# Causal attention of a four-layer forward pass: the jobs of a head pair placed at six points of its step, the masks made in three pieces, and the last batch's output projection summed head pair by head pair in the score banks

## What was changed

Each job gets one of six places in the step: v behind the first score fill, k behind the second, the first xT behind the third and fourth turned parts, q behind the third fill (or between the fifth and sixth turned parts when an xT takes its place), and y at the end of the step. The masks of the next batch are made in three pieces in steps 3, 4 and 5. The last batch's output is no longer four y jobs. For each head pair m a function `last(m)` adds that pair's product with Wo to four sums in the first halves of the score banks 0 to 3, in steps 32 to 35, and VectorE adds the four sums to X at the end.

```diff
@@ -3078,3 +3078,3 @@
     banked = []
-    for i in range(-1, N + 7):
+    for i in range(-1, N + 4):
         if 0 <= i + 1 < N:
@@ -3087,3 +3087,3 @@
             banked.append((i, ("q", i + 1)))
-        if i >= M + 3 and (i - 3) % M < QT and (i - 3) // M <= B:
+        if i >= M + 3 and (i - 3) % M < QT and (i - 3) // M < B:
             banked.append((i, ("y", (i - 3) // M - 1, (i - 3) % M)))
@@ -3092,2 +3092,13 @@
     at = {j: n for n, j in enumerate(jobs)}
+    place = {"v": 0, "k": 1, "y": 5}
+    for i in range(-1, N + 4):
+        now = [j for j in jobs if step_of[j] == i]
+        turning = [j for j in now if j[0] == "xT"]
+        for j in now:
+            if j[0] == "xT":
+                place[j] = 2 + j[2]
+            elif j[0] == "q":
+                place[j] = 4 if turning else 3
+            else:
+                place[j] = place[j[0]]
     by_act = lambda j: j[0] in ("k", "q") or j[0] == "xT" and j[2] == 0
@@ -3118,2 +3129,3 @@
                                    "job_taken_by_act", "job_taken_by_dve"))
+        last_s, added_s = sem(pre + "last_full"), sem(pre + "last_added")
         scores = [[PS[:, 0, :], PS[:, 1, :]], [PS[:, 2, :], PS[:, 3, :]]]
@@ -3121,2 +3133,4 @@
         O, JOB = PS[:, 6, :], PS[:, 7, :]
+        LAST = [PS[:, q, 0:D] for q in range(QT)]
+        LAST_AT = {(N, 0): (0, 1), (N, 1): (2, 3), (N, 2): (4,), (N + 1, 1): (5,), (N + 2, 1): (6,), (N + 3, 0): (7,)}
         passed = K["passed"]
@@ -3257,5 +3271,20 @@
 
-                for i in range(-1, N + 7):
+                def last(m):
+                    if m == 0:
+                        pe.wait_ge(s_read, 3 * N)
+                    pe.wait_ge(a_s, (B - 1) * M + m + 1)
+                    for q in range(QT):
+                        mm = pe.matmul(LAST[q], aT[:, ((B - 1) * M + m) % AT, q * P:(q + 1) * P], wo[:, m, :],
+                                       start=(m == 0), stop=(m == M - 1), skip_group_check=True)
+                        if m == M - 1:
+                            mm.then_inc(last_s, 1)
+
+                for i in range(-1, N + 4):
                     now = [j for j in jobs if step_of[j] == i]
-                    slots = [now[0:1], now[1:2], now[2:]] if len(now) <= 3 else [now[0:1], now[1:3], now[3:]]
+
+                    def placed(n):
+                        for j in now:
+                            if place[j] == n:
+                                job(j)
+
                     for f in range(3):
@@ -3263,4 +3292,5 @@
                             score(i, f)
-                        for j in slots[f]:
-                            job(j)
+                        placed((0, 1, 3)[f])
+                        for m in LAST_AT.get((i, f), ()):
+                            last(m)
                         if f and 0 <= i - 3 < N:
@@ -3269,3 +3299,11 @@
                             turn(i - 2, 2 * f)
+                            if f == 2:
+                                placed(4)
                             turn(i - 2, 2 * f + 1)
+                        elif f == 2:
+                            placed(4)
+                        if f == 1:
+                            placed(2)
+                        if f == 2:
+                            placed(5)
 
@@ -3301,4 +3339,6 @@
                 act.activation(std[:], mv[:, :, 1], ACT.Sqrt, bias=eps[:]).then_inc(std_s, 1)
-                for i in range(-1, N + 7):
+                for i in range(-1, N + 4):
                     now = [j for j in jobs if step_of[j] == i and by_act(j)]
+                    late = [j for j in now if place[j] == 4]
+                    now = [j for j in now if place[j] < 4]
                     if 0 <= i - 1 < N:
@@ -3319,2 +3359,4 @@
                         turned(i - 2, 4)
+                    for j in late:
+                        take(j)
 
@@ -3340,12 +3382,15 @@
 
-                def masks(b):
-                    dve.wait_ge(pad_s, 16 * b + 16)
-                    dve.wait_ge(made, 2)
-                    do(dve.tensor_scalar(keep[:], keep_i[:], 0.0, None, ALU.not_equal))
-                    do(dve.tensor_tensor(vis[:], causal[:], keep[:, None, :].broadcast_to([P, QT, S]), ALU.mult))
-                    do(dve.tensor_reduce(seen[:], vis[:], AX.X, ALU.max))
-                    do(dve.reciprocal(valid[:, b % 2, :], seen[:]))
-                    do(dve.tensor_tensor(valid[:, b % 2, :], valid[:, b % 2, :], seen[:], ALU.mult))
-                    dve.tensor_scalar(bias[:, b % 2, :, :], vis[:], BIG, -BIG, ALU.mult, ALU.add).then_inc(bias_s, 1)
-                    dve.wait_ge(bias_s, b + 1)
+                def masks(b, part):
+                    if part == 0:
+                        dve.wait_ge(pad_s, 16 * b + 16)
+                        dve.wait_ge(made, 2)
+                        do(dve.tensor_scalar(keep[:], keep_i[:], 0.0, None, ALU.not_equal))
+                        do(dve.tensor_tensor(vis[:], causal[:], keep[:, None, :].broadcast_to([P, QT, S]), ALU.mult))
+                    elif part == 1:
+                        do(dve.tensor_reduce(seen[:], vis[:], AX.X, ALU.max))
+                    else:
+                        do(dve.reciprocal(valid[:, b % 2, :], seen[:]))
+                        do(dve.tensor_tensor(valid[:, b % 2, :], valid[:, b % 2, :], seen[:], ALU.mult))
+                        dve.tensor_scalar(bias[:, b % 2, :, :], vis[:], BIG, -BIG, ALU.mult, ALU.add).then_inc(bias_s, 1)
+                        dve.wait_ge(bias_s, b + 1)
 
@@ -3401,4 +3446,10 @@
 
-                for i in range(-1, N + 7):
+                for i in range(-1, N + 3):
                     now = [j for j in jobs if step_of[j] == i and not by_act(j)]
+
+                    def placed(n):
+                        for j in now:
+                            if place[j] == n:
+                                take(j)
+
                     if i == -1:
@@ -3406,3 +3457,4 @@
                             take(j)
-                        masks(0)
+                        for part in range(3):
+                            masks(0, part)
                         continue
@@ -3410,4 +3462,3 @@
                         largest(i, 0)
-                    for j in now[:1]:
-                        take(j)
+                    placed(0)
                     if 0 <= i - 2 < N:
@@ -3422,4 +3473,3 @@
                         largest(i, 2)
-                    for j in now[1:]:
-                        take(j)
+                    placed(3)
                     if 0 <= i - 3 < N:
@@ -3428,4 +3478,10 @@
                         turned(i - 2, 5)
-                    if i % M == 3 and i // M + 1 < B:
-                        masks(i // M + 1)
+                    placed(5)
+                    if 3 <= i % M < 6 and i // M + 1 < B:
+                        masks(i // M + 1, i % M - 3)
+                for q in range(QT):
+                    dve.wait_ge(last_s, q + 1)
+                    x = X[:, (B - 1) * QT + q, :]
+                    dve.tensor_tensor(x, x, LAST[q], ALU.add).then_inc(added_s, 1)
+                dve.wait_ge(added_s, QT)
                 dve.wait_ge(pv_free, sum(not by_act(j) for j in jobs))
```

## The program it belongs to

```python
def _L3_xattn_ref(query, key, value, pad_mask, Wq, Wk, Wv, Wo):
    N_HEADS, EMB_DIM, K_DIM, V_DIM = (16, 256, 64, 64)
    batch, Lq, _ = query.shape
    Lk = key.shape[1]
    q = (query @ Wq).reshape(batch, Lq, N_HEADS, K_DIM)
    k = (key @ Wk).reshape(batch, Lk, N_HEADS, K_DIM)
    v = (value @ Wv).reshape(batch, Lk, N_HEADS, V_DIM)
    logits = jnp.einsum('bqhd,bkhd->bhqk', q, k) / np.sqrt(K_DIM).astype(np.float32)
    causal = jnp.tril(jnp.ones((Lq, Lk), dtype=bool))
    logits = jnp.where(causal[None, None], logits, -jnp.inf)
    keep = (pad_mask != 0)[:, None, None, :]
    logits = jnp.where(keep, logits, -jnp.inf)
    probs = jax.nn.softmax(logits, axis=-1)
    attn = jnp.einsum('bhqk,bkhd->bqhd', probs, v).reshape(batch, Lq, N_HEADS * V_DIM)
    return attn @ Wo
...
x = x + _L3_xattn_ref(_layernorm(x, axis=-1), ctx_1024, ctx_1024, mask_BxS2_if1, L3_xattn_Wq, ...)
x = x + _L3_ffn_ref(_layernorm(x, axis=-1), ...)
return x
```

## Where the time went without the edit

| stretch of the profiled execution | what the trace shows |
|---|---|
| whole span | TensorE busy 88%, VectorE 48%, ScalarE 36%, GpSimd 27% |
| 2360 to 2420 us, plain steps | TensorE busy 60.0 of 60 us, clock 1.00; one step is 13.51 us |
| 2480 to 2520 us, steps with a y job | TensorE busy 37.16 of 40 us, clock 1.00 |
| 2335 to 2345, 2460 to 2470, 2595 to 2605 us, behind the masks of each batch | clock 0.59, 0.86, 0.83 |
| one y job | 16 matmuls, 3.72 us |
| masks of one batch on VectorE | 0.48, 1.29, 2.29, 0.18, 0.16 and 0.69 us, in the order of the code |
| 2802.38 us | GpSimd ends its last scaling |

### Profiler output for the unedited kernel

How to read it: one execution, slowest core, us unless ns; L and a number is a source line. 1 busy time by engine, 2 the same in 40 slices (tenths; PEclk the granted TensorE clock), 3 DMA queues, 4 the chain that set the end, 5 groups by cost and what they waited for, 6 DMA issues and landing times. The chain is left out here.

```text
span 3199.2 us, 42971 instructions
## 1 busy us (share of the span) xinstructions
PE 2817.8 (88%) x14983; PEld 1670.8 (52%) x15036; DVE 1530.8 (48%) x3810; ACT 1142.6 (36%) x2197; POOL 851.7 (27%) x732
## 2 busy tenths in 40 slices
PE   8999868999995999869999999459799989869997
PEld 5555322333334999723333333348445555559997
DVE  4222477877863111277777775541555544441111
ACT  1121413545662333114444445312344434323331
POOL 2000013223002333321122100123355546522332
PEclk9999988999996999879999999669899999979998
DMA  3000033333402999642222220612200000029997
GB/s 117 0 1 1 8 77 68 58 66 64 66 9 88 340 325 318 185 95 61 46 54 44 54 35 7 240 43 33 89 4 4 1 1 1 1 74 340 315 318 217
DMA packets 226227, 309.44 MB, mean 97 GB/s; under 512 B 33060, under 2 KB 176444, under 8 KB 226012
## 3 DMA queue, kind: packets, MB, share of 16 engines
q1 hardware_dynamic: 205516, 273.12, 30.1%
q0 software_dynamic: 20496, 33.57, 4.5%
HBM read 259.10 MB, written 46.66 MB: 96 GB/s over the span
## 5 line engine op out<-in xcount | busy, mean ns | idle before, releaser
L1366 DVE CUSTOM_DVE_ANT_0 PS<-PS,L2a_biasq 128x512 f32<-128x512 f32 x512 | 346.2, 712 | 123.3 <-PE PS L1174 123.0
L1295 ACT ACTIVATE L2a_ex<-PS 128x1024 f32<-128x1024 f32 x256 | 261.3, 1024 | 318.3 <-PE PS L1230 312.8
L1369 DVE TENSOR_REDUCE L1a_mx<-PS 128x1 f32<-128x512 f32 x512 | 326.3, 684 | 55.0 <-PE PS L1174 51.7
L1295 ACT ACTIVATE L1a_ex<-PS 128x1024 f32<-128x1024 f32 x256 | 254.4, 1023 | 235.6 <-PE PS L1227 234.7
L3163 POOL TENSOR_SCALAR L3a_sm<-L3a_sm,L3a_rs 128x128 f32<-128x128 f32 (+3 forms) x256 | 272.4, 1084 | 242.2 <-DVE L3a_rs L3374 237.1
L1227 PE MATMUL PS<-L2a_qst,L2a_kst 99*128 99x512 bf16 x512 | 199.2, 389 | 6.9 <-DMA L2a_qst<-L2a_nT 3.7
L1174 PE MATMUL PS<-L1a_kst,L1a_qst 96*128 96x512 bf16 x512 | 185.8, 399 | 13.8 <-DMA L1a_qst<-L1a_q_parts 12.4
L1174 PE MATMUL PS<-L2a_kst,L2a_qst 96*128 96x512 bf16 x512 | 183.6, 399 | 8.5 <-DVE L2a_mx L1366 6.1
L1230 PE MATMUL PS<-L2a_biask,identb 128*128 128x512 bf16 x459 | 177.4, 387 | 0.0
L1901 ACT ACTIVATE L1f_hT<-PS,L1f_b 128x128 f32<-128x128 f32 x312 | 89.0, 368 | 220.8 <-PE PS L1859 220.8
L1901 ACT ACTIVATE L3f_hT<-PS,L3f_b 128x128 f32<-128x128 f32 x312 | 89.0, 368 | 191.0 <-PE PS L1859 190.9
(11 more groups left out here) (576 smaller groups left out, 4850.6 us busy)
## 6 DMA issues: line engine op xcount, KB each, us to landing
L1f_w<-in_L_ffn_w_dram SPq DMA_DIRECT2D x78, 1024.0 KB, 8.0
L3f_w<-in_L_ffn_expert_w_dram SPq DMA_DIRECT2D x78, 1024.0 KB, 7.9
L1a_kst<-L1a_k_parts SPq DMA_DIRECT2D x96, 128.0 KB, 4.5
L2a_kst<-L2a_k_parts SPq DMA_DIRECT2D x96, 128.0 KB, 4.2
L2f_w<-in_L_ffn_fc1s_dram SPq DMA_DIRECT2D x8, 1024.0 KB
L2f_w<-in_L_ffn_fc2s_dram SPq DMA_DIRECT2D x8, 1024.0 KB
L1a_k_parts<-L1a_parts SPq DMA_DIRECT2D x8, 768.0 KB, 3.5
L1a_qst<-L1a_q_parts SPq DMA_DIRECT2D x96, 64.0 KB, 5.2
```

The lines of the kernel that those rows point to most:

```text
L1295: act.activation(ex[:, n % NE, :], scores[w % 2], ACT.Exp, scale=scale).then_inc(s_exp, 1)
L1366: ins = dve.tensor_tensor_reduce(o, o, biasq[:, q, half * 512:(half + 1) * 512], 1.0, -3e38, ALU.add, ALU.max, mx[:, q, h, half:half + 1])
L1369: ins = dve.reduce_max(mx[:, q, h, half:half + 1], o, AX.X)
```

## Forecast, written ahead of the run

TensorE, busy without a gap, was taken as the bound; 15.5 + 8 + 6 + 4 + 14 = 47.5 us saved, taken as 46 for small new waits, gave 3166 us, range 3150 to 3184.

## On the chip

The kernel now needs 1.7% less time.

The changed kernel takes 3155.1 us (median of five executions, 3153.15 to 3156.98). The kernel before, timed beside it, takes 3207.89 us (3198.68 to 3212.64). The ratio is 0.9833 with a 95% interval of 0.9816 to 0.9851, so the change is worth about 53 us. The profiled execution took 3153.15 us, its span is 3151.4 us.

The account below looks back on a forecast made before the run.

Parts of the forecast that it names:

- two terms together: Attention stage: 15.5 us back from waits in steps with a y job, 4 us from those around turning x.
- Steps with a y job: TensorE's waits for ScalarE's copies on the one JOB bank, 6.7 + 8.8 us, all come back: 15.5 us.
- One statement of the prediction: In steps with a y job, k and q, and q and y, stand back to back on the one JOB bank.
- Masks: Late v copy behind VectorE's mask block: 8 of 11.0 us of k waits back; 6 us more from the clock.
- 6 us of clock: Slow clock behind the mask stall, one k job 3.33 instead of 1.98 us: costs about 7 us, 6 counted.
- The danger that it named: VectorE takes y before mask pieces and next scores; nine stalls cost 44 us against 18, time 3224 us; slower 0.01.
- Turning of x: q's wait for the xT copy, 2.9 us, and xT jobs' some 4 us on ScalarE: 4 of 7 us back.
- Tail: Stage end: four y jobs give way to one pair's matmuls and four additions; 15 us saved less 1, 14 us.
- the 1 us charged: Steps 32 to 34: seven pairs' 6.5 us of matmuls, against 5.4 us of waits for GpSimd, cost 1 us.
- The prediction's step that GpSimd ends the chain there: Steps 32 to 34: GpSimd's scaling ends the chain, so the added 6.5 us of matmuls is charged only 1 us.

## Looking back

### Why the prediction was right, and where its terms were off

The prediction was 3166 us in a range of 3150 to 3184, forecast as faster; 3155.1 us was measured. The direction and the range held. The terms summed to 47.5 us, and the stage got 48.6 us shorter between the two traces. That the sum came this close is in part luck: the new places of the jobs gave 25.2 us where two terms together had 19.5, the tail gave 8.4 us where 14 had been forecast, and the two errors nearly cancelled.

**Main cause.** In its steady part TensorE has no idle time to hide a wait in: 13.51 us busy out of 13.51 in a plain step, before and after. The change took waits out of its queue, and with them the drops of the clock behind the longest ones. With the old places of the jobs put back alone, the kernel took 3181.73 us and the stage's steps were 25.2 us longer than in the changed kernel. With the masks made in one block again, it took 3167.86 us and the steps were 13.1 us longer. With the last batch's output in four separate jobs again, it took 3164.88 us, and the tail was 8.7 us longer. These three sum to 47.0 us of the 48.6. The other 1.6 us is not attributed; the steps behind the masks differ by more than that between two executions of the kernel before.

**Steps with a y job: right mechanism, size too small.** The forecast was 15.5 us, the sum of the listed waits (6.7 us of q on the copy of k, 8.8 us of y on the copy of q). Some 14.0 us of it belong to the ten such steps in which no x is turned. With the old places put back alone, eight of them take 18.72 us again instead of 16.97, and the other two, which stand behind a second mask piece, 19.42 instead of 17.54: 17.8 us in all. The listed idle time, 0.68 + 0.74 = 1.42 us a step, is not the whole loss. Measured from start to start, q began 2.66 us behind k before, and now products begin 1.91 us behind k (0.75 us). y began 1.87 us behind the third score fill, of which only 1.06 us is the usual spacing (0.81 us). The rest is closer spacing around y: what follows y starts 3.54 us behind it instead of 3.65, and y starts 0.72 us behind the last turned parts of the step, where the next step's scores stood at 0.81 before. These sum to 1.76 us, against 1.75 measured.

**One statement of the prediction was wrong: q and y did not stand back to back.** Between them stood products, two turned parts and a score fill, 4.4 us from q's end to y's start. y waited all the same, because ScalarE copied q only at 2444.96 us, 3.8 us behind the end of its matmuls. ScalarE first waited 4.21 us for a turned part that TensorE made behind q, and then did two exponentials. The Trainium skill, "TensorE: Matmul & The Clock Gate", section "Architectural detail: the array is 16× 32×32, not 1× 128×128", says that ScalarE and VectorE serve their queues strictly in order. This trace agrees for ScalarE: q was ready at 2441.21 us, and ScalarE stood idle until 2443.38 us for the turned part ahead of it in its queue. With q alone put right behind k, and y left at the end of the step, a y step took 17.71 us: 0.74 us for the pair k and q, and 1.01 us for y's place.

**Masks: right in the waits, the clock's part varies.** The forecast was 8 us of waits and 6 us of clock. With the masks in one block again the k jobs waited 10.5 us for v instead of 1.6, 8.9 us more, and the steps took 4.2 us more than that, 13.1 us in all. The clock's part can also be read from TensorE's busy time in the three steps behind the masks, where the work is the same. It was 51.6 us in the changed kernel, 52.3 with the old places (masks in pieces, clock 1.00 in all three), and 56.0 with the masks in one block. In two executions of the kernel before it was 59.2 and 63.2. So the low clock cost some 4 us in one execution and some 7 and 11 us in two others; the forecast's 6 us lies among these, and one execution would not have shown the size. What remains of the masks' cost is 0.65 us of wait in one step behind a first piece, and 0.19, 0.57 and 0.57 us in the steps behind the second pieces, 2.0 us where the prediction kept 3. The danger that it named, that VectorE now takes y ahead of a mask piece and of the next scores, is real but small. In the step without a y job VectorE began the second piece 0.07 us behind the start of the next scores, in a step with one 0.45 us behind it, and the loss is 0.19 against 0.57 us. With the old places of the jobs these three steps lost 0.70 us each.

**Turning of x: right mechanism, size a little too small.** The forecast was 4 us. With the old places put back alone, the step that turns x and has no y job took 1.66 us more, and the two that have both took 2.60 us more each, 6.9 us together. The prediction had 5.5 us for these three steps: 4 us around xT and 1.5 us of y's waits. If each of the three owes 1.66 us to the places of xT and q, that is an estimate of 5.0 us; how the 2.60 us divide is not shown.

**Tail: wrong by 5.6 us, a term mis-sized by a factor of two.** The prediction took 0.93 us for one head pair's product with Wo. Four jobs of 3.72 us hold the work of eight pairs, so a pair takes 14.9 / 8 = 1.86 us, and the trace after shows 1.89 us. Thus 13 us of matmuls moved into the last steps, not 6.5, against 5.4 us of waits for GpSimd. The forecast gain was 14 us; 8.4 us came. The end behind the last copy of products did shrink as foreseen, from 18.1 to 3.7 us. The last copy itself moved from 27.7 to 33.9 us behind the last pair's first scores, which gives back 6.1 of these 14.5 us. With 13 us of work and 5.4 us of waits for GpSimd one would count 7.6 us; of the 1.5 us less, a 0.70 us wait for VectorE in the last step that is gone as well explains a part, and measured from start to start the moved matmuls took 12.7 us, a little less than the 13. When the products of seven pairs were left out, the tail took 31.8 us instead of 37.5, so the moved work costs 5.7 us there and not the 1 us charged. The same profile shows TensorE waiting 2.01 us for GpSimd again; in the changed kernel no such wait is listed. The prediction's step that GpSimd ends the chain there therefore fails for the changed kernel: TensorE has enough work not to wait for it.

**The 53 us of the medians against 48.6 us in the traces.** The time measured is 11 us under the forecast of 3166. Of these, 4.2 us come from the starting point: the forecast counted from 3212.11 us, and beside the changed kernel the kernel before took 3207.89. The other 6.8 us are the gain of 52.8 us against 46. The traced execution of the kernel before was one of its shorter ones, 3200.96 us. A second traced one took 3209.97 us; of its 9.0 us more, 3.7 us lie in the three steps behind the masks, at clocks of 0.80, 0.88 and 0.82 instead of 0.80, 0.94 and 0.94, and 4.3 us ahead of the stage. Against this one the stage after is 52.4 us shorter. So in these two the change also took away a part that varies. It is not the whole spread: with the old places put back alone and the masks in pieces, executions still ran from 3176.84 to 3189.09 us. Where that, and the 4.3 us ahead of the stage, come from was not looked into.

### What to carry to other kernels

Where TensorE is never idle, place the small jobs that share one PSUM bank so that each one's copy is done before the next comes, and count what stands ahead of that copy in the copying engine's queue. Value such a move by the distance between starts with and without the wait, not by the listed idle time alone (1.75 us against 1.42 us here). When work is moved into a tail, compare its whole time with the waits that are really there: 13 us into 5.4 us of waits gave back 6.1 us of the 14.5 us saved behind it.

### What the runs showed of the hardware that was not expected

The same stall does not always cost the same clock. In steps 12 and 20 of three profiles (two of the kernel before, one with the masks in one block) TensorE stood idle for 3.36 to 3.50 us and then did the same k job in 1.99, 3.22, 3.27, 3.33, 3.58 or 3.78 us, where 1.98 us is the time at clock 1.00 and 3.78 us nearly twice that. TensorE had been busy up to the stall in every case. The 1.99 and the 3.27 us both stand behind a wait of 3.36 us in one and the same execution. In steps 12 and 20 of the two profiles of the kernel before, the idle time ahead of the k job is the same 3.49 us within 0.01, and the step took 26.58 to 29.15 us. The Trainium skill, "TensorE: Matmul & The Clock Gate", section "What's actually happening", says that the clock has two levels, 1.2 and 2.4 GHz, and that the number of slow matmuls at a kernel's start varies between runs of one kernel. These numbers agree with two levels, and show the same variation behind a stall in the middle of a kernel.

The clock also fell behind a shorter wait. In the tail, behind a wait of 2.01 us for GpSimd with two of 1.1 to 1.2 us close ahead of it, the same eight product matmuls took 1.72 us in both profiles of the kernel before (clock 1.00 in the first), 2.72 us where seven pairs' products were left out (clock 0.61), and 2.80 us with the last batch's four separate jobs (clock 0.59). There it cost next to nothing: the last copy of products came only 0.3 us later than in the kernel before, because the slow matmuls took the place of the next wait for GpSimd, 1.15 us. In the steps behind the masks the step grew with the slow matmuls, from 26.58 to 29.15 us behind the same 3.49 us. So a saved stall on a full TensorE is worth its own length and, in some executions, up to about as much again.
